# A four-layer graph network: chunks turned amid products, normalizations moved and split, the output in two parts

### What is the reference?

```python
def _layernorm(x, axis=-1, eps=1e-05):
    m = jnp.mean(x, axis=axis, keepdims=True)
    v = jnp.var(x, axis=axis, keepdims=True)
    return (x - m) / jnp.sqrt(v + eps)

# second layer; the fourth has the same sum, then a linear map, relu and a second linear map
norm = deg_inv_sqrt[row] * deg_inv_sqrt[col]
out = jax.ops.segment_sum(norm[:, None] * embedding[row], col, num_segments=N)

x = _layernorm(x + _L0_gnn_ref(...), axis=-1)   # "x0": attention and a feed-forward net
x = _layernorm(x + _L1_gnn_ref(...), axis=-1)   # "x1": first sum, k = 0
x = _layernorm(x + _L2_gnn_ref(...), axis=-1)   # "x2": attention with typed weights
x = _layernorm(x + _L3_gnn_ref(...), axis=-1)   # "x3": second sum, k = 1
```

### Which lines change?

For the first and third normalizations (`x0`, `x2`) ScalarE executes one tile operation after another beside VectorE's next work; for `x1` it stays two tiles ahead of TensorE's transposes; for `x3` VectorE takes 13 tiles and ScalarE 12, each part with its own store. The table of the second sum is computed from the `X` that is not yet normalized. TensorE turns a chunk a quarter into the next one's products. `T1` is multiplied by `dis` (and `X` added in the first sum) before the chunks are scanned. Some loads share a semaphore, and the load of the last tile of `x` waits for a later signal.

```diff
-            act.wait_ge(zeros_ready, 1)
+            act.wait_ge(iotas_ready, 2)
...
+            def normed(t):
+                return nc.scalar.activation(X[:, t, :], X[:, t, :], ACT.Identity, bias=mean[:, t:t + 1], scale=rstd[:, t:t + 1])
...
             sqrt_var("x0")
+            act.wait_ge(*event("V:x x0"))
+            for t in range(NT):
+                last = normed(t)
+            done(last, "normed x0")
...
-            turned_tiles(TS["typed"], residual)
+            def normed_x1(t):
+                normed(t).then_inc(TS["typed"]["normed"], 1)
+
+            turned_tiles(TS["typed"], residual, normed_x1)
...
             sqrt_var("x2")
+            act.wait_ge(SS["table"], 2)
+            for t in range(NT):
+                last = normed(t)
+            done(last, "normed x2")
...
             sqrt_var("x3")
+            act.wait_ge(*event("V:x x3"))
+            for t in halves[1]:
+                last = normed(t)
+            done(last, "late x3")
...
             def sum_products(k):
...
-                for n in range(NCH + 1):
-                    if n < NCH:
-                        ...
-                        for hi in range(NT):
-                            for part in range(3):
-                                mm = nc.tensor.matmul(...)
-                        mm.then_inc(S["product"], 1)
-                    if n >= 1:
-                        m = n - 1
-                        pe.wait_ge(S["scanned"], done_chunks + m + 1)
-                        ...
+                for n in range(NCH):
+                    ...
+                    for hi in range(NT):
+                        if n and hi == NT // 4:
+                            turned(n - 1)
+                        for part in range(3):
+                            mm = nc.tensor.matmul(...)
+                    mm.then_inc(S["product"], 1)
+                turned(NCH - 1)
...
             def next_x(name):
 
-                layernorm(X, name, None, masked=True)
-                done(v.tensor_scalar(X[:, NT - 1, :], X[:, NT - 1, :], row_ok[:, 0:1], None, ALU.mult), "x " + name)
+                spread_of(name)
+                done(v.tensor_scalar(rstd[:, NT - 1:NT], rstd[:, NT - 1:NT], row_ok[:, 0:1], None, ALU.mult))
+                done(v.scalar_tensor_tensor(mean[:, :], mean[:, :], -1.0, rstd[:, :], ALU.mult, ALU.mult), "x " + name)
...
             def gcn_sum(k):
-                told(v.tensor_tensor(T1[:, :, :], X[:, :, :], over_nodes(dis[k]), ALU.mult), S["table"], k + 1)
+                if k == 0:
+                    after_act("normed x0")
+                    told(v.tensor_tensor(T1[:, :, :], X[:, :, :], over_nodes(dis[k]), ALU.mult), S["table"], k + 1)
+                else:
+                    v.tensor_tensor(apart[:, :], rstd[:, :], dis[k][:, :], ALU.mult)
+                    done(v.tensor_tensor(var[:, :], mean[:, :], dis[k][:, :], ALU.mult))
+                    for t in range(NT):
+                        last = v.tensor_scalar(T1[:, t, :], X[:, t, :], apart[:, t:t + 1], var[:, t:t + 1], ALU.mult, ALU.add)
+                    told(last, S["table"], k + 1)
...
                 told(v.tensor_tensor(low, R[:, :, :], middle, ALU.subtract), S["parts"], k + 1)
+                done(v.tensor_tensor(T1[:, :, :], T1[:, :, :], over_nodes(dis[k]), ALU.mult))
+                if k == 0:
+                    done(v.tensor_tensor(T1[:, :, :], T1[:, :, :], X[:, :, :], ALU.add))
...
-                    done(v.tensor_tensor(T1[:, ts, :], T1[:, ts, :], summed[:, ts, :], ALU.add))
                     for t in part:
-                        if k == 0:
-                            last = v.scalar_tensor_tensor(X[:, t, :], T1[:, t, :], dis[k][:, t:t + 1], X[:, t, :], ALU.mult, ALU.add)
-                        else:
-                            last = v.tensor_scalar(R[:, t, :], T1[:, t, :], dis[k][:, t:t + 1], None, ALU.mult)
+                        last = v.scalar_tensor_tensor((R if k else X)[:, t, :], summed[:, t, :], dis[k][:, t:t + 1], T1[:, t, :], ALU.mult, ALU.add)
...
-            layernorm(X, "x3", "x x3")
+            spread_of("x3")
+            done(v.scalar_tensor_tensor(mean[:, :], mean[:, :], -1.0, rstd[:, :], ALU.mult, ALU.mult), "x x3")
+            for t in halves[0]:
+                last = v.tensor_scalar(X[:, t, :], X[:, t, :], rstd[:, t:t + 1], mean[:, t:t + 1], ALU.mult, ALU.add)
+            last.then_inc(event("V:late x3")[0], 1)
...
+            at = halves[1][0]
+            sp.wait_ge(*event("V:late x3"))
+            sp.dma_start(view(out[0:at * 128, :], "(t p) d -> p t d", p=128), X[:, 0:at, :]).then_inc(stored_out, 16)
+            sp.wait_ge(*event("A:late x3"))
+            sp.dma_start(view(out[at * 128:(NT - 1) * 128, :], "(t p) d -> p t d", p=128), X[:, at:NT - 1, :]).then_inc(stored_out, 16)
```

More of the change, by code:

```diff
@@ L446, in gnn_kernel @@
         x_loaded, weights_loaded = sem("x_loaded"), sem("weights_loaded")
-        wqkv_loaded = sem("wqkv_loaded")
-        zeros_ready, iotas_ready, consts_ready = sem("zeros_ready"), sem("iotas_ready"), sem("consts_ready")
+        iotas_ready, consts_ready = sem("iotas_ready"), sem("consts_ready")
         neutral_written = sem("neutral_written")
-        lanes_loaded, types_loaded = sem("lanes_loaded"), sem("types_loaded")
+        lanes_loaded = sem("lanes_loaded")
         hr_scattered = sem("hr_scattered")
@@ L470, in gnn_kernel @@
         norms = ("ln1", "ln2", "x0", "x1", "x2", "x3")
-        turns = {"var": norms, "sd": norms, "ln": ("ln1", "ln2"), "x": ("x0", "x1", "x2", "x3"),
+        turns = {"var": norms, "sd": norms, "ln": ("ln1", "ln2"), "x": ("x0", "x1", "x2", "x3"), "normed": ("x0", "x2"), "late": ("x3",),
                  "deg": ("deg0", "deg1"), "sqrt": ("deg0", "deg1"), "fd": ("0", "1"), "fe": ("0", "1"),
@@ L527, in _ @@
                 for tile, source in type_loads:
-                    sp.dma_start(tile, source).then_inc(types_loaded, 16)
+                    sp.dma_start(tile, source).then_inc(lanes_loaded, 16)
             whole = EL * (LANES - 1)
@@ L644, in _ @@
             sum_stores(1)
-            sp.wait_ge(*event("V:x x3"))
-            sp.dma_start(view(out[0:(NT - 1) * 128, :], "(t p) d -> p t d", p=128), X[:, 0:NT - 1, :]).then_inc(stored_out, 16)
+            at = halves[1][0]
[3 more added lines that the diff above has]
+            sp.dma_start(view(out[at * 128:(NT - 1) * 128, :], "(t p) d -> p t d", p=128), X[:, at:NT - 1, :]).then_inc(stored_out, 16)
             sp.dma_start(out[(NT - 1) * 128:N, :], X[0:LAST, NT - 1, :]).then_inc(stored_out, 16)
-            sp.wait_ge(stored_out, 32)
+            sp.wait_ge(stored_out, 48)
         @block.gpsimd
@@ L657, in _ @@
             nc.gpsimd.iota(part_id_i[:, :], pattern=[[0, 1]], base=0, channel_multiplier=1).then_inc(iotas_ready, 1)
-            nc.gpsimd.memset(X[:, NT - 1, :], 0.0).then_inc(zeros_ready, 1)
+            nc.gpsimd.memset(X[:, NT - 1, :], 0.0)
             nc.gpsimd.iota(tile_i[:, :], pattern=[[128, EBLK]], base=0, channel_multiplier=1)
@@ L752, in _, with turned_tiles @@
             for tile, source in qkv_loads:
-                nc.scalar.dma_start(tile, source).then_inc(wqkv_loaded, 16)
+                nc.scalar.dma_start(tile, source).then_inc(x_loaded, 16)
             nc.scalar.dma_start(X[:, 0:NT - 1, :], view(a["x"][0:(NT - 1) * 128, :], "(t p) d -> p t d", p=128)).then_inc(x_loaded, 16)
-            act.wait_ge(zeros_ready, 1)
+            act.wait_ge(iotas_ready, 2)
             nc.scalar.dma_start(X[0:LAST, NT - 1, :], a["x"][(NT - 1) * 128:N, :]).then_inc(x_loaded, 16)
-            def turned_tiles(S, use):
+            def turned_tiles(S, use, ahead=None):
+                for t in range(2 if ahead else 0):
+                    ahead(t)
                 for t in range(NT):
@@ L766, in turned_tiles @@
                         use(t - 1, 1 - b)
+                    if ahead and t + 2 < NT:
+                        ahead(t + 2)
                 use(NT - 1, (NT - 1) % 2)
+            def normed(t):
+                return nc.scalar.activation(X[:, t, :], X[:, t, :], ACT.Identity, bias=mean[:, t:t + 1], scale=rstd[:, t:t + 1])
             def sqrt_var(name):
@@ L959, in done, with turned_tiles @@
                 ins.then_inc(event("P:" + name)[0], 1)
-            def turned_tiles(S, source, product, normed=None):
+            def turned_tiles(S, source, product, normed=None, at_a_time=1):
                 def flip(t, b):
-                    if normed and t % NORMED == 0:
-                        pe.wait_ge(normed, t // NORMED + 1)
+                    if normed and t % at_a_time == 0:
+                        pe.wait_ge(normed, t // at_a_time + 1)
                     wait(pe, S["xT"], t - 1)
@@ L977, in _ @@
             pe.wait_ge(PV.sem, PV["ident"])
-            pe.wait_ge(x_loaded, 32)
-            pe.wait_ge(wqkv_loaded, 16 * len(qkv_loads))
+            pe.wait_ge(x_loaded, 16 * (2 + len(qkv_loads)))
             def project(t, b):
```

(40 more changed lines are left out.)

### Where does the old version spend its time?

One profiled execution on the slowest core, in us unless ns is written; L12 is line 12 of the kernel. 1 busy time (PEld: TensorE's weight loads), 2 busy tenths in 40 slices (PEclk: granted clock), 3 DMA queues, 4 the chain that ended last, 5 costly groups with the idle time before them and its releaser, 6 DMA issues.

```text
span 3227.7 us, 42971 instructions
## 1 busy us (share of the span) xinstructions
PE 1875.9 (58%) x13470; PEld 1558.8 (48%) x13502; DVE 2163.9 (67%) x4919; ACT 1347.0 (42%) x3209; POOL 1670.5 (52%) x1763
## 2 busy tenths in 40 slices
PE   2576777766655652665549943554555555551794
PEld 1466666665555542634434433554554555541343
DVE  2489999975566655769990075777777777776204
ACT  1333333343333421315540015777777777771002
POOL 0577777777777751000001224777777777773021
PEclk7777777777777766875559976777777777775897
DMA  3656666656556621004455412444434444342551
GB/s 92 209 184 192 190 188 189 189 188 189 187 187 187 189 89 37 1 1 125 134 161 214 150 41 69 121 119 115 126 114 116 125 115 125 115 115 68 208 191 48
DMA packets 237534, 435.96 MB, mean 135 GB/s; under 512 B 61417, under 2 KB 165186, under 8 KB 234962
## 3 DMA queue, kind: packets, MB, share of 16 engines
q1 hardware_dynamic: 157628, 259.31, 22.4%
q0 software_dynamic: 68992, 168.64, 20.4%
q10 hardware_dynamic: 10774, 6.13, 0.8%
HBM read 271.31 MB, written 162.63 MB: 134 GB/s over the span
## 4 chain that ended last, share of the span: by engine, by line
PE 29%; POOL 27%; DVE 22%; issue 15%; DMA 4%; SPq 2%; ACT 1%; DVEq 0%; POOLq 0%; ACTq 0%
POOL zone L715 17%; PE ps L1221 9%; POOL zone L677 7%; PE ps L1031 6%; PE ps L1092 5%; DVE zone L1840 5%; DVE zone L1841 2%; DMA zone<-h_d,zone 2%; PE ps L1043 2%; DVE zone L1536 1%; DVE zone L1946 1%; PE ps L1184 1%; DVE zone L1533 1%; POOL zone L723 1%; PE ps L1056 1%
## 5 line engine op out<-in xcount | busy, mean ns | idle before, releaser
L677 POOL DMA_INDIRECT zone<-kv_d,T_ends x830 | 789.5, 951 | 353.7 <-issue 250.1
L715 POOL DMA_INDIRECT zone<-h_d,zone x744 | 702.3, 944 | 253.0 <-issue 217.3
L1252 PE MATMUL ps<-zone 128*128 128x132 f32 x3150 | 508.8, 338 | 459.9 <-ACT zone L906 459.9
L1252 PEld LDWEIGHTS ps<-zone 128*128 128x128 f32 x3150 | 496.5, 249 | 472.2 <-ACT zone L906 451.1
L901 ACT ACTIVATE zone<-zone 128x128 f32<-128x128 f32 x1600 | 473.3, 387 | 9.7 <-DMA zone<-src_rows_d 9.7
L1031 PE MATMUL ps<-R,zone 128*128 x1664 | 298.3, 354 | 209.0 <-issue 191.7
L1031 PEld LDWEIGHTS ps<-R,zone 128*128 128x128 f32 x1664 | 279.8, 262 | 221.1 <-issue 221.1
L1221 PE MATMUL ps<-zone 128*128 128x512 bf16 (+1 forms) x1472 | 304.7, 366 | 95.5 <-DVE zone L1854 94.2
L702 POOL DMA_INDIRECT sums_d<-hb,sum_to_i x40 | 38.8, 970 | 568.3 <-ACT hb L879 558.5
L1092 PE MATMUL ps<-zone 128*128 128x136 f32 x1664 | 272.0, 321 | 45.7 <-issue 43.8
L1092 PEld LDWEIGHTS ps<-zone 128*128 128x128 f32 x1664 | 244.0, 220 | 74.5 <-issue 61.2
(11 more groups left out here) (458 smaller groups left out, 2796.3 us busy)
## 6 DMA issues: line engine op xcount, KB each, us to landing
zone<-adj_d SPq DMA_DIRECT2D x18, 3200.0 KB, 10.9
parts_d<-zone SPq DMA_DIRECT2D x104, 544.0 KB, 3.8
state_att<-zone SPq DMA_DIRECT2D x62, 884.0 KB, 3.9
adj_d<-zone SPq DMA_DIRECT2D x18, 1600.0 KB, 7.6
zone<-labels_d SPq DMA_DIRECT2D x52, 512.0 KB, 6.5
zone<-kv_d,T_ends POOLq DMA_INDIRECT x830
zone<-h_d,zone POOLq DMA_INDIRECT x744
zone<-src_rows_d ACTq DMA_DIRECT2D x66, 64.0 KB, 2.9
```

The lines of the kernel that those rows point to most:

```text
L677: nc.gpsimd.indirect_dma_start(out=ring_slots[:, h % RING, at, :], out_offset=None, in_=kv_d, in_offset=bass.IndirectOffsetOnAxis(ap=edge_ ...
L715: nc.gpsimd.indirect_dma_start(out=gathered[b][:, j * w:(j + 1) * w], out_offset=None, in_=table, in_offset=bass.IndirectOffsetOnAxis(ap=i ...
L1252: mm = nc.tensor.matmul(chosen_in[b], chosen_by[b][:, t, :], H_rows[:, t, 0:D + H2], start=(t == 0), stop=(t == NT - 1))
```

### How long did it take before?

| What | Value |
|---|---|
| Time, median of 3 runs | 3232.88 us (3227.27 to 3233.18) |
| The profiled execution's own time | 3229.47 us |
| Its span in the trace | 3227.7 us |
| Busy: TensorE, VectorE, ScalarE, GpSimd | 58%, 67%, 42%, 52% |
| First sum, 1690 to 1860 us: TensorE busy, granted clock | 155.22 us, 0.96 |
| Second sum, 3000 to 3165 us: TensorE busy, granted clock | 156.58 us, 0.97 |
| 75 matmuls of the last chunk of a sum (128 columns) | 4.35 us |
| 128x512 matmuls of a sum, back to back in the chain | 10.74 us for 49 |
| ScalarE, a 128x128 float32 activation (line 901) | 387 ns each; 473.3 us for 1600 |

### Did it help?

The kernel now needs 0.8% less time.

The changed kernel takes 3204.16 us (median of 4 runs, 3201.70 to 3207.05) against 3230.07 us (4 runs, 3227.13 to 3233.18): 25.9 us less, a ratio of 0.992 with a 95% interval of 0.9903 to 0.9937. The profiled execution took 3203.75 us, its span is 3201.9 us. The page's busy times hardly move: TensorE 1873.0 us, VectorE 2152.1, ScalarE 1380.5, which is 33.5 us more than before, and GpSimd 1670.7.

The account below looks back on a forecast made before the run. One engine at a time carries the chain: VectorE in normalizations and gathering sums, GpSimd's scatters behind the last chunks. Gains 6.3 + 6.0 + 3.3 + 2.4 + 6.8 + 5.6 = 30.4 us give 3202 us, between 3194 and 3211.

Parts of the forecast that it names:

- x0: First normalization, ending its layer: moved to ScalarE while VectorE builds the adjacency; 6.5 us out, 0.3 in, 6.3 us saved.
- x1: Second normalization: ScalarE prepares a tile at a time ahead of TensorE, hidden by VectorE's mask chain; 6.0 us saved.
- x2: Third normalization: a tile-wise pass of about 6.5 us makes the table from raw X, dropping the 3.49 us table pass; 3.3 saved.
- x3: Last normalization: VectorE takes 13 tiles (3.4 us), ScalarE 12 (3.6 to 4.6 us), store starts earlier; 2.4 us saved.
- Turning: Scatters behind the last chunks: six instead of ten follow one another, ending 3.4 us earlier in both sums; 6.8 us saved.
- The node's own term: Tails of both sums: two additions replaced by passes over T1 hidden under the products; 3.6 and 2.0 us saved.
- The strongest way to a slower end: TensorE's in-order scan wait stalls products some 2 us in 20 chunks and lowers its clock: about 3240 us; slower, chance 0.02.

### Why was the prediction right, and the term that was too large?

The prediction was 3202 us, between 3194 and 3211, from gains of 30.4 us. Measured were 3204.16 us, 25.9 us less than before. That the time was met within 2.2 us while the gain fell 4.5 us short is in part luck: the forecast started from 3232.88 us for the kernel before, and its four runs with the result have a median of 3230.07 us.

The main cause is the normalizations. Each used to be a VectorE pass of 6.5 us that everything behind it waited for. With the normalizations alone changed (and with them the output in two parts and the load signals of the start), the transposes of the sums' chunks and the addition of each node's own term as before, the kernel took 3212.10 against 3227.51 us, 15.4 us less, and in its trace the four stretches from statistics to next work were 18.1 us shorter; with them alone put back, the kernel took 3219.54 us, 15.4 us more than the changed one, and 18.2 us more in those stretches.

Term by term, the forecast against the traces of before and after:

- x0, where ScalarE's pass was to lie beside VectorE's adjacency work: 6.3 us forecast (its own terms, 6.5 out and 0.3 in, give 6.2), 6.38 measured. The pass took 9.7 us, but ScalarE's next work, a copy of TensorE's results, came only at 1396.87 us, 12.6 us after the pass ended.
- x1, tile by tile ahead of TensorE: 6.0 forecast, 5.86 measured. VectorE's chain of mask operations on the tiles that TensorE has multiplied kept its period of 1.97 us a tile.
- x2, the table straight from the raw X: 3.3 forecast, 3.06 measured.
- x3, shared by two engines, stored in two parts: 2.4 forecast, 2.92 measured. ScalarE's 12 tiles took 4.72 us, more than the 3.6 to 4.6 forecast, and the pass ended 1.55 us sooner behind the statistics than before. The other 1.37 us lie behind it: from the end of the pass to the end of the kernel it is 7.43 us after 8.80, with the first store gone at 3193.21 us, while ScalarE was still at work. The difference is in the issue of the last, short store on SyncE's queue: it takes 3.46 and 3.47 us in the three kernels that store the output before it in one part, 2.03 to 2.12 us in the five that store it in two. So about half of this gain is the output's, a part that the forecast had only as "the store starts earlier". No run has the split of the pass without the split of the store.
- Turning, that is transposing, a chunk amid the next chunk's products: 6.8 forecast for both sums, 5.6 measured. This is the term that was mis-sized most. The forecast counted from the end of the last full chunk's products and had 3.4 us a sum there; its own figures, four scatters of 1.27 us fewer and a start 1.4 us later, give 3.7. Measured, from that chunk's scan to the first scatter behind it is 3.09 us after 1.27, 1.82 us later, and to the start of the last scatter 9.39 us after 12.66, so 3.27 us less. The forecast also left out that the transposes of the chunk before it, which used to come behind those products, now come ahead of their end: they put 0.48 us more in front of it (the step from first to second scan is 16.66 us where it was 16.18 and 16.19). From first scan to last scatter the gain is therefore 2.8 us a sum. With the turning alone put back both sums took 145.4 us again, where the change has 142.6.
- The node's own term, multiplied and added ahead instead of behind the loaded sums: 5.6 forecast, 5.37 measured from the last scatter on. VectorE's stretches behind the loads are 3.71 and 2.06 us shorter, 5.77 in sum, and the loads landed 0.2 us later in each sum. With the own term alone put back those stretches grew by 3.72 and 2.07 us.

The issue of the last store, before and after:

```profile
3219.35 3.46 SPq L647 DMA_DIRECT2D out_x<-X  x1
```

```profile
3194.93 2.03 SPq L649 DMA_DIRECT2D out_x<-X  x1
```

The measured gains of the rewritten stretches are 29.2 us of the 30.4. The 3.4 us between this and the 25.8 of the two spans, for which the forecast had no term, lie where the change rewrites nothing: +2.1 us in the first layer, +0.96 in the adjacency, +0.5 in the attention over the edges, and small ones of both signs. No run shows them to be a cost of the change, and most of what was measured speaks for a spread between executions. In whole times the four kernels that were timed beside each other were 28.5, 25.4, 12.2 and 23.5 us faster than the kernel before (the change with one early load, and the change with its turning, its normalizations and its own term put back), and their rewritten stretches are 29.1, 23.5, 11.1 and 23.4 us shorter: no steady loss of 3.4 us is left over, though each of these gains is known to several us only. But the attention over the edges took 1085.3, 1085.6 and 1086.2 us in the three profiled executions with x1 normalized by VectorE and 1085.8 to 1088.1 in the five with ScalarE's tile operations, so that a cost of up to about 1 us there is not excluded. The first layer ended at 1365.1, 1367.2, 1365.8, 1374.3, 1365.5, 1367.6, 1374.0 and 1365.2 us in the eight kernels that were profiled, one execution each; the start of the change put alone on the kernel before left the time at 1.0005 of it (0.9995 to 1.0014), and an earlier load of the last tile of x did not shorten the first layer. What makes two of eight executions 6 to 9 us longer there than the others is not settled; both have a lower granted clock in that layer (0.74 and 0.75, the others 0.75 to 0.77). The times of whole kernels therefore give these parts only roughly, and the stretches give them to one or two tenths.

The adjacency and the first chunk of a sum show one source of this spread. TensorE has been idle for 17 to 77 us there, starts at a granted clock of 0.50, its level of 1.2 GHz, and goes to 2.4 GHz after a while that differs. The views of stretches at the start of the second sum, before and after (window and its length, busy time and count of TensorE, its weight loads, VectorE, ScalarE and GpSimd, then granted clock, DMA share and GB/s):

```profile
3005.00:3010.00 5.00, 4.88 (x12) 1.81 (x12) 0.00 (x0) 0.00 (x0) 0.00 (x0) 0.50 1.06 454
3010.00:3015.00 5.00, 5.00 (x24) 2.13 (x22) 0.00 (x0) 0.00 (x0) 0.00 (x0) 0.94 0.09 36
```

```profile
2987.00:2992.00 5.00, 4.41 (x12) 1.78 (x14) 3.63 (x2) 0.00 (x0) 0.00 (x0) 0.56 0.97 420
2992.00:2997.00 5.00, 5.00 (x24) 2.23 (x23) 0.00 (x0) 0.00 (x0) 0.00 (x0) 1.00 0.19 82
```

After is at full clock all through its second stretch of 5 us, before is not yet: from the first matmul to the first scan it took 18.98 us before and 18.11 after, and 17.93 to 19.38 us in the eight kernels, for the same 75 matmuls. The order of the eight is that of the clock granted in the first 10 us: 0.85 in the shortest and 0.70 in the longest. The Trainium skill, "TensorE: Matmul & The Clock Gate", section "What's actually happening", says the same of the mechanism: the array rests at the lower clock, sustained activity releases the higher one, and the point where this happens shifts from run to run. The trace agrees that the point moves; whether the change moves it was not tested.

The strongest way to a slower end, TensorE's in-order wait for the scan amid every chunk and so stalling it, did not come: the scan was done before TensorE reached the seventh of the next chunk's 25 tiles, and the steps between scans are 16.65 us with and without the change. TensorE waits for a scan only in the small last chunk, 0.53 us, and behind it, 0.73 us.

### What carries over to other kernels?

A pass over all tiles between two serial stages costs its full length. Given to an engine that idles there (x0), or fused into the consumer's loop two tiles ahead (x1), nearly all of it came back, 6.4 and 5.9 us, even where the other engine needs half as much time again (here 9.7 us for 6.5). Where VectorE had to keep a pass of its own (x2) or half of one (x3), it was about 3 us. When work is moved forward in a loop, count it at its new place as well: the tail here became 3.27 us shorter and the loop 0.48 us longer. For parts of a few us in a kernel of 3200, compare stretches between the same events rather than whole times, which spread by 5 to 17 us here.

### What did the runs show of the hardware?

ScalarE's operation with a scale and a bias from columns costs more than the one with a bias alone: 0.49 us a 128x128 float32 tile and 9.72 us for 25 in a row, 0.389 each, where the Square of the same shape has 0.387 us and 473.3 us for 1600, 0.296 each. The forecast for x3 had taken the Square's two prices as its bounds, 3.6 to 4.6 us for 12 tiles, and they took 4.72. The Trainium skill, "ScalarE: Activation LUTs", section "What ACT_TABLE_LOAD costs", prices such an operation at 186 ns, 0.833 ns for each element of a row and about 93 ns for each column operand, with an overlap between neighbours of about 93 ns; an estimate by that page is 480 ns for one and 387 ns in a row, and the trace agrees with both.

TensorE's start after an idle stretch, at 1.2 GHz first and at 2.4 GHz later, was worth 1.45 us of spread in one chunk of 75 matmuls (17.93 to 19.38 us, at 0.85 to 0.70 granted in the first 10 us). VectorE's tile operation with two column operands kept the price of the pass it replaces, 6.50 us for 25 tiles. And GpSimd's scatters of 128 rows followed one another every 1.27 us, before and after, so that what counted is how many of them lie behind the last full chunk's products, ten before and six after, and when the first can start.
